# Attention stage: scores of four heads per issue, turned copies two units later, one root per graph, join in one piece

### Which function is being tuned?

```python
# x: (16, 512, 128) f32; adj: (512, 512); four layers, the change lies in the last
x = _layernorm(x + _L0_gnn_ref(...)); x = _layernorm(x + _L1_gnn_ref(...)); x = _layernorm(x + _L2_gnn_ref(...))

def _L3_gnn_ref(h, W, adj):                      # per graph: 512 rows, 4 heads of 32
    qkv = (h @ W).reshape(16, 512, 3, 4, 32).transpose(2, 0, 3, 1, 4)
    q, k, v = qkv[0], qkv[1], qkv[2]
    mask = jnp.where(adj == 0, -jnp.inf, 0.0)
    scores = jnp.einsum('bhid,bhjd->bhij', q, k) / np.sqrt(32) + mask
    attn = jax.nn.softmax(scores, axis=-1)
    out = jnp.einsum('bhij,bhjd->bhid', attn, v)
    return out.transpose(0, 2, 1, 3).reshape(16, 512, 128)
x = _layernorm(x + _L3_gnn_ref(x, W, adj))
```

### Which lines change?

The scores of all four heads of a row tile are issued together, behind the first transposition of the tile before, and wait until VectorE has read all four banks. ScalarE copies a turned unit two units later instead of one. The output's division, the residual add and the moments stand behind one unit on VectorE instead of behind three. Each graph has its own square root and leaves for the output on its own, and the layer norm's input is kept in `res` instead of `fin`.

```diff
--- before.py
+++ after.py
@@ -1643,13 +1643,13 @@
                                   start=True, stop=True)
                 mm.then_inc(f_vm, 1)
 
-            def scores(b, u, it, p):
-
-                if it == 0 and p == 0:
+            def scores(b, u, it):
+
+                if it == 0:
                     e.wait_ge(f_qc, b + 1)
                     e.wait_ge(f_kc, b + 1)
-                e.wait_ge(f_sc, b * UNITS + it * HEADS + 2 * p + 2)
-                for hd in (2 * p, 2 * p + 1):
+                e.wait_ge(f_sc, b * UNITS + it * HEADS + HEADS)
+                for hd in range(HEADS):
                     hp = slice(hd * HD, (hd + 1) * HD)
                     e.matmul(sbank[hd][:, :], qT[u][hp, it * P:(it + 1) * P], kT[u][hp, :], start=True,
                              stop=True).then_inc(f_s, 1)
@@ -1689,11 +1689,11 @@
             def body(b, u, first, last):
                 for it in range(T):
                     for p in range(2):
-                        if it + 1 < T:
-                            scores(b, u, it + 1, p)
-                        elif not last:
-                            scores(b + 1, 1 - u, 0, p)
                         turn(b, it * HEADS + 2 * p)
+                        if p == 0 and it + 1 < T:
+                            scores(b, u, it + 1)
+                        elif p == 0 and not last:
+                            scores(b + 1, 1 - u, 0)
                         turn(b, it * HEADS + 2 * p + 1)
                         if p == 0 and it:
                             weigh(b, u, it - 1)
@@ -1717,8 +1717,7 @@
             queries(0)
             keys(0)
             values(0)
-            for p in range(2):
-                scores(0, 0, 0, p)
+            scores(0, 0, 0)
             batches(e, body)
             weigh(B - 1, 1, T - 1)
             back(B - 1, True)
@@ -1756,33 +1755,31 @@
                 e.wait_ge(f_pv, HEADS * (b + 1) * T + 2 * HEADS)
                 e.activation(oT, pv[:, :], ACT.Copy).then_inc(f_oc, 1)
 
-            def roots(b):
-
-                e.wait_ge(f_ve, b + 2)
-                e.activation(lve[:, :, 1, :], lve[:, :, 0, :], ACT.Sqrt).then_inc(f_sq, 2)
-
             def body(b, u, first, last):
                 for n in range(UNITS):
                     prob(b, u, n)
-                    if n and not by_vector(n - 1):
-                        turned(b, n - 1)
+                    if n == 0 and not first:
+                        turned(b - 1, UNITS - 2)
+                    if n >= 2 and not by_vector(n - 2):
+                        turned(b, n - 2)
                     if n == 2 and not first:
                         o_copy(b - 1)
-                    if n == 10 and u == 0 and not first:
-                        roots(b - 2)
-                    if n == 7 and not last:
+                    if n == 7 and not first:
+                        norm_scalar(e, f_ve, f_sq, b - 1, 0)
+                    if n == 6 and not last:
                         x_copy(b + 1)
-                    if n == 9 and not last:
+                    if n == 8 and not last:
                         q_copy(b + 1, 1 - u)
-                    if n == 11 and not last:
+                    if n == 10 and not last:
                         k_copy(b + 1, 1 - u)
 
             x_copy(0)
             q_copy(0, 0)
             k_copy(0, 0)
             batches(e, body)
+            turned(B - 1, UNITS - 2)
             o_copy(B - 1)
-            roots(B - 2)
+            norm_scalar(e, f_ve, f_sq, B - 1, 0)
 
         def l3_vector(e):
             for first, k in ((f_r, TWO), (f_sc, RING), (f_pt, RING), (f_done, MORE)):
@@ -1798,7 +1795,7 @@
             def maximum(b, u, n):
 
                 g = b * UNITS + n
-                e.wait_ge(f_s, g + 2 - n % 2)
+                e.wait_ge(f_s, g + HEADS - n % HEADS)
                 e.wait_ge(f_p, g + 1)
                 settle(e)
                 e.tensor_tensor_reduce(scr[:, n % RING, :], sbank[n % HEADS][:, :], mask[:, n // HEADS, :],
@@ -1810,7 +1807,7 @@
                 e.wait_ge(f_pv, HEADS * (b * T + n // HEADS + 1))
                 e.tensor_copy(turned_to(n), tbank[n % 2][:, :].rearrange("p (j i) -> p j i", j=T)).then_inc(f_ptc[n % 2], 1)
 
-            def divide(b, u):
+            def join(b, u):
 
                 e.wait_ge(f_p, (b + 1) * UNITS + RING)
                 e.reciprocal(rs[u], sm[u]).then_inc(f_rs, 1)
@@ -1820,34 +1817,28 @@
                                 misc[:, :].rearrange("p (a d) -> p a d", d=HD),
                                 rs[u].rearrange("p t h -> p (t h)").unsqueeze(2).to_broadcast([P, T * HEADS, HD]),
                                 ALU.mult).then_inc(f_o, 1)
-
-            def join(b, u):
-
-                e.wait_ge(f_out[u], (b - u) * (16 // 2) + MORE)
                 e.wait_ge(f_o, b + 1 + MORE)
-                e.tensor_tensor(fin[:, u, :, :], res[:, 0, :, :], xa[:, u, :, :], ALU.add).then_inc(f_r, 1)
-
-            def moments(b, u):
-
+                e.tensor_tensor(res[:, 1, :, :], res[:, 0, :, :], xa[:, u, :, :], ALU.add).then_inc(f_r, 1)
                 e.wait_ge(f_r, b + 1 + TWO)
-                st = Steps(e, f_n, b * 3 - u)
+                st = Steps(e, f_n, b * 3)
                 for t in range(T):
-                    ins_ = e.bn_stats(lbs[:, u, t, :], fin[:, u, t, :])
+                    ins_ = e.bn_stats(lbs[:, 0, t, :], res[:, 1, t, :])
                 st(ins_)
                 settle(e)
                 for t in range(T):
-                    ins_ = e.bn_aggr(lmv[:, u, t, :], lbs[:, u, t, :])
+                    ins_ = e.bn_aggr(lmv[:, 0, t, :], lbs[:, 0, t, :])
                 st(ins_)
-                e.tensor_scalar(lve[:, u, 0, :], lmv[:, u, :, 1], EPS, None, ALU.add).then_inc(f_ve, 1)
+                e.tensor_scalar(lve[:, 0, 0, :], lmv[:, 0, :, 1], EPS, None, ALU.add).then_inc(f_ve, 1)
 
             def leave(b, u):
 
-                if u == 0:
-                    e.wait_ge(f_sq, b + 2)
-                    e.reciprocal(lve[:, :, 2, :], lve[:, :, 1, :]).then_inc(f_n, 2)
-                    e.wait_ge(f_n, b * 3 + 6)
+                e.wait_ge(f_sq, b + 1)
+                e.reciprocal(lve[:, 0, 2, :], lve[:, 0, 1, :]).then_inc(f_n, 1)
+                e.wait_ge(f_n, b * 3 + 3)
+
+                e.wait_ge(f_out[u], (b - u) * (16 // 2) + MORE)
                 for t in range(T):
-                    ins_ = e.tensor_scalar(fin[:, u, t, :], fin[:, u, t, :], lmv[:, u, t, 0:1], lve[:, u, 2, t:t + 1],
+                    ins_ = e.tensor_scalar(fin[:, u, t, :], res[:, 1, t, :], lmv[:, 0, t, 0:1], lve[:, 0, 2, t:t + 1],
                                            ALU.subtract, ALU.mult)
                 ins_.then_inc(f_done, 1)
 
@@ -1858,26 +1849,17 @@
                         turned(b, n - 2)
                     if n == 1 and not first:
                         turned(b - 1, UNITS - 1)
-                    if n == 4 and not first:
-                        divide(b - 1, 1 - u)
                     if n == 5 and not first:
                         join(b - 1, 1 - u)
-                    if n == 6 and not first:
-                        moments(b - 1, 1 - u)
-                    if n == 12 and u == 0 and not first:
-                        leave(b - 2, 0)
-                    if n == 13 and u == 0 and not first:
-                        leave(b - 1, 1)
-                    if n == 14 and not last:
+                    if n == 9 and not first:
+                        leave(b - 1, 1 - u)
+                    if n == 13 and not last:
                         v_copy(b + 1, 1 - u)
 
             v_copy(0, 0)
             batches(e, body)
             turned(B - 1, UNITS - 1)
-            divide(B - 1, 1)
             join(B - 1, 1)
-            moments(B - 1, 1)
-            leave(B - 2, 0)
             leave(B - 1, 1)
 
         NW = 9
```

### What does the profiler show before the change?

One profiled execution on the slowest core, in us unless ns is written; L12 is line 12 of the kernel. 1 busy time (PEld: TensorE's weight loads), 2 busy tenths in 40 slices (PEclk: granted clock), 3 DMA queues, 4 the chain that ended last, 5 costly groups with the idle time before them and its releaser, 6 DMA issues. The chain is left out here.

```text
span 4771.4 us, 88918 instructions
## 1 busy us (share of the span) xinstructions
PE 3835.7 (80%) x27514; PEld 2563.1 (54%) x27514; DVE 3088.5 (65%) x12822; ACT 1245.8 (26%) x4316; POOL 1308.8 (27%) x5439
## 2 busy tenths in 40 slices
PE   6549999999999999999999998999600036778887
PEld 2238888877777766666655444454300023545554
DVE  4555555555555555556777996999999962335555
ACT  1212222222222223323332221222100001136666
POOL 0015555555666666664333000000000000000000
PEclk8869999999999999999999999999855558988998
DMA  1000000000000000000000000000000000000000
GB/s 37 26 22 2 2 2 2 2 2 2 2 2 2 2 2 2 2 1 2 1 1 1 0 0 0 0 0 0 0 0 0 0 8 4 0 2 10 5 8 14
DMA packets 29914, 20.24 MB, mean 4 GB/s; under 512 B 2672, under 2 KB 28784, under 8 KB 29552
## 3 DMA queue, kind: packets, MB, share of 16 engines
q1 hardware_dynamic: 29552, 15.80, 1.1%
HBM read 11.61 MB, written 4.19 MB: 3 GB/s over the span
## 5 line engine op out<-in xcount | busy, mean ns | idle before, releaser
L314 PE MATMUL bank<-below,ones 128*128 128x320 f32 (+2 forms) x1274 | 516.6, 487 | 0.0
L203 PEld LDWEIGHTS bank<-QX,v_col 128*128 128x128 f32 x2550 | 322.4, 189 | 312.9 <-DVE QX L504 294.5
L908 PE MATMUL bank<-junk,fm 128*128 128x512 f32 x1024 | 460.3, 592 | 0.0
L203 PE MATMUL bank<-PW 128*128 128x128 f32 (+13 forms) x2978 | 437.2, 281 | 1.2 <-DVE PW L534 0.4
L203 PE MATMUL bank<-QX,v_col 128*128 128x128 f32 x2550 | 411.9, 291 | 21.1 <-ACT v_col L289 6.3
L203 PEld LDWEIGHTS bank<-PW 128*128 128x128 f32 x2978 | 381.6, 190 | 48.6 <-DVE PW L534 44.2
L203 PE MATMUL bank<-sc,ones 128*128 128x128 f32 x1532 | 333.4, 300 | 33.6 <-ACT arena L276 23.3
L2006 PE MATMUL bank<-stats,ones 128*128 128x1 f32 x2 | 0.6, 348 | 443.7 <-DVE stats L1314 443.7
L331 PE MATMUL bank<-X,arena 128*2 128x128 f32 x7392 | 320.3, 274 | 21.6 <-DVE X L551 8.0
L908 PEld LDWEIGHTS bank<-junk,fm 128*128 128x128 f32 x1024 | 194.6, 190 | 244.9 <-issue 244.9
L478 DVE RECIPROCAL sc<-bank 128x1 f32<-128x1 f32 x383 | 64.4, 168 | 395.0 <-PE bank L203 395.0
(11 more groups left out here) (485 smaller groups left out, 8656.1 us busy)
## 6 DMA issues: line engine op xcount, KB each, us to landing
xs<-in_x SPq DMA_DIRECT2D x32, 256.0 KB, 2.9
out_dram<-arena SPq DMA_DIRECT2D x16, 256.0 KB, 2.3
adj<-in_adj SPq DMA_DIRECT2D x1, 1024.0 KB, 5.8
junk<-in_level_masks SPq DMA_DIRECT2D x1, 896.0 KB, 4.4
arena<-in_L_gnn_alpha_train SPq DMA_DIRECT2D x1, 256.0 KB, 2.9
arena<-in_L_gnn_b SPq DMA_DIRECT2D x4, 64.0 KB, 5.8
arena<-in_L_gnn_W SPq DMA_DIRECT2D x1, 192.0 KB, 2.2
w1raw<-in_L_gnn_W SPq DMA_DIRECT2D x1, 128.0 KB, 4.9
```

Source lines behind the costliest of these rows:

```text
L203: return e.matmul(o, weights, m, **kw)
L314: e.matmul(bank[7][:, 0:width], ones[:, :], below[:, 0, 0:width], start=True, stop=True)
L908: mm = e.matmul(bank[4 + k][:, :], hN[:, k, t, :], BT[:, t, :], start=False, stop=(t == T - 1))
```

### How fast was the old version?

| what | value |
|---|---|
| median of 3 runs | 4766.4 us (4763.2 to 4768.65) |
| the profiled execution: its time, its span | 4773.34 us, 4771.4 us |
| busy over the span | PE 80%, DVE 65%, ACT 26%, POOL 27% |
| mean granted TensorE clock | 0.909 of full speed |

### What was predicted before the run?

It took TensorE to bound the attention stage: 4.2 us a graph saved, 1.4 us given back, the rest 2.8 us, over 16 graphs 45 us, so 4721 us, range 4682 to 4762.

### Faster or slower?

Change in run time: +2.3%.

The changed kernel took 4874.7 us (median of 4 runs, 4871.3 to 4878.0) against 4767.0 us before (4763.2 to 4768.7). The ratio is 1.0227, with a 95% interval of 1.0209 to 1.0245: 108 us slower. The profiled execution took 4874.36 us, with a span of 4872.3 us and a mean granted clock of 0.911 (before 0.909).

A forecast was written before the change was run, and what follows sets the result against it.

The forecast's parts named there:

- TensorE bounds the stage: Attention stage: of a graph's 32.0 us, TensorE is busy for 27.2 us, VectorE for 18.0 and ScalarE for 20.5.
- four heads to run side by side: TensorE's scores: four heads in about 1.06 us instead of 2.12, taking 4.2 us off a graph.
- I give back 1.4 us a graph.: Attention stage: losses from idle VectorE, the join and table loads, set against 4.2 us saved, leaving 2.8 us a graph.
- The comparison behind the 1.4 us: Row tile: scores (1.06 us), four maxima at about 0.66 us and one or two copies come near TensorE's own turn.
- the join, which starts a unit later: VectorE: should save some of the 3.6 us a graph waiting for transposed output, but holds up second row tile's maxima.
- two more table loads for every two graphs: ScalarE, just before a tile's first exponent: a root for each graph adds loads of 1.28 us, 1.3 us a graph.
- Its strongest way to the other side: Overlap stops at two heads; lost double buffering costs TensorE 0.6 us a row tile, 38 us: 4805 us; slower 0.12.

### Why was the prediction wrong?

The kernel became 108 us slower (4767.0 to 4874.7 us, ratio 1.0227), and the prediction had said 4721 us, 45 us faster. The main cause is the group of four: TensorE may issue a row tile's scores only when VectorE has taken all four maxima of the tile before, and VectorE may start on a tile only when all four scores are there. TensorE's idle time in the attention stage rose from 70 to 224 us while its busy time fell by only 53 us. The four PSUM banks, which had worked as two buffers of two, became one buffer of four. With the scores alone put back to pairs ahead of the transposition the kernel took 4752.6 us, 0.4% faster than before, where the whole change is 2.3% slower. With the place kept, each pair behind a transposition, the kernel took 1.0038 of before (4785.4 us beside 4764.0 us), so in the presence of the rest of the change the group costs 1.9%, some 90 us.

- TensorE bounds the stage, the prediction said. That held before: 455 of 525 us busy. It doesn't hold after: 402 of 626 us. A saving on the bounding engine counts only as long as it remains the bound, and the same edit took that away.
- It expected four heads to run side by side and to save 1.06 us a row tile, 68 us in all. This was right. Eight score records stand in the chain with 1.14 us at full clock, where four records had 1.06 us; the scores' busy time fell from 156.9 to 96.0 us, 61 us. One head alone wasn't run; if it takes the 1.06 to 1.13 us of a pair or of one 512-column product over all 128 rows, four together are an estimated 3.7 to 4.0 times as fast as one by one. The Trainium skill ("TensorE: Matmul & The Clock Gate", Measured speedup vs the span model) gives 3.07 times for four row tiles of 32; the estimate from this trace is higher.
- "I give back 1.4 us a graph." This is the step that failed. It stood for three things together: VectorE's idle time in each score group, the join, and the table loads. The loads alone were put at 1.3 us, so the loss of double buffering was left at nearly nothing. TensorE's idle time rose from 70 to 224 us, 9.6 us a graph: 76.5 us more for maxima, and 96.8 us more for ScalarE's copies, for which its matmuls had not waited before, less some 18 us of other waits that went. The comparison behind the 1.4 us set scores, four maxima and one or two copies, about 4.4 to 5.1 us, against TensorE's turn of a row tile, about 5.3 us, each as the bare sum of its pieces. It left out that the loop also holds whatever VectorE and ScalarE have placed between the units. In one tile of the trace the join stood ahead of the last two maxima (4.43 us of idle TensorE), and in the next tile a copy, two exponents, two table loads and a lagging copy of ScalarE stood between two groups of scores, 11.5 us from one to the next. With pairs, a bank pair in hand bridges much of such a hole: the same join, roots and lag then ran in a kernel 0.4% faster than before.
- It expected the join, which starts a unit later, to save part of VectorE's wait of 3.6 us a graph for the transposed output. The wait did go, from 53.3 us in the stage to 2.6 us. It came back one instruction earlier: VectorE's copies of turned units waited 227.4 us for transpositions instead of 113.1 us. An engine that works in order waits at whatever comes first.
- It counted two more table loads for every two graphs, 1.3 us a graph on ScalarE. The size was right: 1.28 us each, two for each graph where there had been one. Putting join, moments and roots back together gave 0.6%, 28 us (ratio 1.0169 after 1.0227), and it also brought back VectorE's wait for the transposed output (57.9 us). What the loads alone cost wasn't run.
- Its strongest way to the other side was lost double buffering, at 0.6 us a row tile, and only if four heads didn't overlap. The mechanism was the right one; its condition was not needed and its price was too low. With only the scores changed in the kernel before, the overlap was there in full (63 us less busy time) and the kernel was still 0.7% slower, 4810.8 us, since idle time rose by 105 us. That is 1.6 us of idle time a row tile. In the whole change it is 2.4 us.

Each head's scores go to a PSUM bank of their own, so a group of four takes all four banks at once; VectorE waited 69.4 us for scores against 22.2 us before. The Trainium skill ("TensorEngine Tiling (Array Packing)", Gotcha 1: PSUM Pressure) says that different row tiles write to different PSUM banks. The kernel is written so, and no run here put two heads into one bank.

The parts don't add up. The scores alone cost 36 us and the rest alone gained some 22 us (both from a run beside 4774.4 us for the kernel before), which makes 14 us, and together they cost 108 us: some 94 us arise only where both are present. With the group in place, undoing the lag alone gave 29 us and undoing join and roots alone 28 us, by the ratios; undoing the lag and the earlier feature, query and key copies together, with join and roots already as before, gave 45 us. What the places of those copies cost by themselves wasn't run, and neither was the group with one of its two waits (TensorE's for four maxima, VectorE's for four scores) alone.

### What carries over to other kernels?

Before merging two small issues into one larger one, count the buffers on the consumer's side: if the larger issue takes all of them, producer and consumer take turns, and all that either has placed between its units enters the loop. Look for the longest such stretch on the consumer's engine as well as at its average for a tile; here the longest kept TensorE idle for 4.43 us. A saving on the bounding engine must be set against that engine's idle time after the change, and when one wait is removed and the time stays, look for the same idle time under another releaser.

### What was not expected of the hardware?

A switch of ScalarE's table stood in the trace of the changed kernel as 1.28 us with nothing behind it: the load started at 4459.13, the square root at 4460.42, the load back at 4460.64 and the exponent at 4461.94 us. And the same 3,890 or so TensorE instructions of the stage took 455.4 us at a mean granted clock of 0.89 (the kernel before) and 435.1 us at 0.92 (pairs, with the rest of the change), so in these two executions some 20 us came through the clock, at nearly equal idle time (70 and 66 us). Whether that kernel brings the higher clock about or its profiled run happened to have it, one execution of each doesn't show: over all runs beside each other the median clock of the whole span was 0.913 against 0.910, and single runs of the kernel before differed by as much as 23 us (4761.5 us at 0.915, 4784.8 us at 0.909).
